# One more pair of row tiles by Strassen's seven products, and a new order of the work around it

### Which function is being tuned?

```python
# x: 32 x 64 x 1024, seen as 2048 rows of 1024
h = einsum('bct,bcd->bdt', x, cond_w[subjects]) + cond_b[subjects]      # 64 x 64 mix per batch entry
p = softmax(h @ centroids.T / 0.1);  hits = p > 0.01                    # 64 clusters
query_sel = any(hits, axis=1);  cluster_sel = any(hits, axis=0)
row_sel = cluster_sel[assignments]
dense = h @ ffn_w.T + ffn_b                                             # 2048 x 1024 x 1024, f32
out = x + where(query_sel[:, None] & row_sel[None, :], dense, 0)
```

### Which lines change?

Pair 4 moves from the plain pairs to the Strassen pairs, between pairs 2 and 5, so 49 Strassen products and four plain ones are left. The parts of tiles 10 and 11 are written after the third and the fourth plain product, those of tiles 12 and 13 without a wait for plain products. ScalarE writes the upper parts of tiles 14 and 15 around the scores of pair 6, copies the scores of pair 2 ahead of the upper part of tile 7, and rounds T1, T2, T3 and T4 at other places. GpSimd takes the lower part of tile 10. VectorE's parks of pair 4 go, and its differences and splits of weights stand at other places. TensorE does the mixes of tiles 12 to 15 with the scores of pair 5 among them, and the count of hits and its spread come after P5 of pair 6 and P5 of pair 7, not after P1 and P2 of pair 7.

```diff
-PLAIN = [3, 4]
-PAIR_ORDER = [6, 7, 0, 1, 2, 5]
+PLAIN = [3]
+PAIR_ORDER = [6, 7, 0, 1, 2, 4, 5]
...
-for _s, _t in ((0, 1), (1, 2), (2, 5)):
+for _s, _t in ((0, 1), (1, 2), (2, 4), (4, 5)):
...
+PARTS_FREE = {10: 3, 11: 4}
...
-PARKED_LATE = {0: [("D21", 3), ("D22", 3)], 1: [("D11", 4), ("D12", 4)], 2: [("D21", 4), ("D22", 4)]}
+PARKED_LATE = {0: [("D21", 3), ("D22", 3)]}
...
-PLAIN_PRODUCTS = [(b, PLAIN[0]) for b in ("D11", "D21", "D12", "D22")] + [(b, PLAIN[1]) for b in ("D12", "D22", "D11", "D21")]
+PLAIN_PRODUCTS = [(b, PLAIN[0]) for b in ("D11", "D21", "D12", "D22")]
...
@@ GpSimd
-            pool.wait_ge(y_lo_even, 6)
+            lower(pool, 10, y_lo_even)
             lower(pool, 12, y_lo_even)
             lower(pool, 14, y_lo_even)
...
             make_s1(7)
             lower_left(("P5", 7))
+            lower_left(("P6", 6))
             make_s3(7)
             make_s2(7)
-            lower_left(("P6", 6))
             lower_left(("P6", 7))
...
@@ -569,9 +566,9 @@
             def upper(i):
                 act.wait_ge(y_kept, i + 1)
-                if i in (10, 12):
-                    act.wait_ge(plain_done, 4 if i == 10 else 8)
+                if i in PARTS_FREE:
+                    act.wait_ge(plain_done, PARTS_FREE[i])
                 act.activation(y_hi[i // 2 % 2][:, i % 2, :, :], y_all[:, i, :, :], ACT.Copy).then_inc(y_hi_ready, 1)
             def scores_from_psum(n):
@@ -614,15 +611,17 @@
             upper(2)
             upper(3)
             for i in range(4, 10):
-                if i % 2 == 0:
+                if i in (4, 6):
                     scores_from_psum(i // 2 - 2)
-                else:
+                elif i % 2:
                     exponentials(i // 2 - 2)
                 if i == 6:
                     act.wait_ge(w_loaded["B11"], 16)
                     round_w("B11", 0)
                     round_w("B11", 1)
                 if i == 7:
+                    scores_from_psum(2)
                     act.wait_ge(w_loaded["B21"], 16)
                     round_w("B21", 0)
                 if i == 8:
@@ -644,20 +643,20 @@
             exponentials(4)
             upper(10)
             upper(11)
+            act.wait_ge(w_diff["T1"], 2)
+            round_w("T1", 0)
+            upper(12)
+            round_w("T1", 1)
+            upper(13)
             scores_from_psum(5)
             exponentials(5)
-            act.wait_ge(plain_done, 6)
-            act.wait_ge(w_diff["T1"], 2)
-            round_w("T1", 0)
-            round_w("T1", 1)
+            upper(14)
+            scores_from_psum(6)
+            upper(15)
             act.wait_ge(w_diff["T2"], 2)
             round_w("T2", 0)
             round_w("T2", 1)
-            upper(12)
-            upper(13)
-            upper(14)
-            upper(15)
             def upper_left(product):
                 p, s = product
@@ -669,24 +668,23 @@
                     act.wait_ge(product_done, FREED_BY[product] + 1)
                 act.activation(left_parts(product)[0], left_source(product), ACT.Copy).then_inc(left_hi, 1)
-            scores_from_psum(6)
             upper_left(("P5", 6))
             exponentials(6)
             scores_from_psum(7)
-            exponentials(7)
             upper_left(("P5", 7))
             upper_left(("P6", 6))
+            exponentials(7)
             upper_left(("P6", 7))
             act.wait_ge(product_done, AT["P2", 7] + 1)
             act.wait_ge(w_diff["T3"], 2)
             round_w("T3", 0)
             round_w("T3", 1)
+            upper_left(("P1", 0))
+            upper_left(("P2", 0))
             act.wait_ge(w_diff["T4"], 2)
             round_w("T4", 0)
             round_w("T4", 1)
-            upper_left(("P1", 0))
-            upper_left(("P2", 0))
             for product in SPLITS[SPLIT_AT["P2", 0] + 1:]:
                 upper_left(product)
@@ -890,44 +888,39 @@
             park("D12", 3)
             diff_w("T3", "B22", "B12", 0, ["=T1", "B12"])
             diff_w("T3", "B22", "B12", 1, ["=T1", "B12"])
+            diff_w("T2", "B22", "T1", 0, ["=T3", "B22"])
             park("D22", 3)
-            lower(dve, 10, y_lo_even)
+            diff_w("T2", "B22", "T1", 1, ["=T3", "B22"])
             lower(dve, 11, y_lo_odd)
-            diff_w("T2", "B22", "T1", 0, ["=T3", "B22"])
-            diff_w("T2", "B22", "T1", 1, ["=T3", "B22"])
-            park("D12", 4)
             add_cond_bias(12)
-            diff_w("T4", "B21", "T2", 0, ["B21"])
-            centre(5)
-            diff_w("T4", "B21", "T2", 1, ["B21"])
-            find_hits(5)
-            park("D22", 4)
             add_cond_bias(13)
-            split_w(dve, "T1", 0)
-            split_w(dve, "T1", 1)
-            park("D11", 4)
-            split_w(dve, "T2", 0)
-            split_w(dve, "T2", 1)
-            park("D21", 4)
             dve.wait_ge(parked_ready, 4 * len(PLAIN))
             dve.tensor_tensor(ffn_bias[:, BANK:2 * BANK], ffn_bias[:, BANK:2 * BANK], ffn_bias[:, 0:BANK],
                               ALU.subtract).then_inc(bias_diff, 1)
             lower(dve, 13, y_lo_odd)
+            diff_w("T4", "B21", "T2", 0, ["B21"])
+            centre(5)
             add_cond_bias(14)
             add_cond_bias(15)
+            find_hits(5)
             lower(dve, 15, y_lo_odd)
+            split_w(dve, "T1", 0)
+            split_w(dve, "T1", 1)
             centre(6)
             find_hits(6)
+            take_e1(6)
+            sum_c11(6)
+            split_w(dve, "T2", 0)
             centre(7)
             find_hits(7)
+            diff_w("T4", "B21", "T2", 1, ["B21"])
+            split_w(dve, "T2", 1)
+            take_e1(7)
+            sum_c11(7)
+            dve.wait_ge(counted, 1)
+            dve.tensor_scalar(hit_any[:, :], ps_score_t[0:K, 0:1].to_broadcast([K, P]), 0.0, None, ALU.is_gt).then_inc(any_ready, 1)
             dve.wait_ge(hits_ready, PAIRS)
             dve.tensor_reduce(query_bits[:, :], hits[:, :, :], AX.X, ALU.max, negate=True).then_inc(masks_ready, 1)
-            take_e1(6)
-            sum_c11(6)
-            dve.wait_ge(counted, 1)
-            dve.tensor_scalar(hit_any[:, :], ps_score_t[0:K, 0:1].to_broadcast([K, P]), 0.0, None, ALU.is_gt).then_inc(any_ready, 1)
-            take_e1(7)
-            sum_c11(7)
             for h, bank in enumerate((ps_score, ps_score_t)):
                 dve.wait_ge(spread, h + 1)
                 dve.tensor_scalar(row_bits[:, h * BANK:(h + 1) * BANK], bank[:, :], 0.0, -1.0,
@@ -1136,34 +1131,32 @@
             mix_next(11)
             plain_product("D12", 3)
             plain_product("D22", 3)
-            plain_product("D12", 4)
             mix_next(12)
+            mix_next(13)
             score(5)
-            plain_product("D22", 4)
-            turn_scores(5)
-            mix_next(13)
-            plain_product("D11", 4)
-            plain_product("D21", 4)
             mix_next(14)
             mix_next(15)
+            turn_scores(5)
             score(6)
             whole_product("P1", 6)
             turn_scores(6)
+            whole_product("P2", 6)
             score(7)
-            whole_product("P2", 6)
+            whole_product("P1", 7)
             turn_scores(7)
-            whole_product("P1", 7)
+            whole_product("P2", 7)
+            whole_product("P5", 6)
             pe.wait_ge(hits_ready, PAIRS)
             for i in range(TILES):
                 mm = pe.matmul(ps_score_t[0:K, 0:1], hits[:, i, :], ones_col[:, :], start=(i == 0), stop=(i == TILES - 1))
             mm.then_inc(counted, 1)
-            whole_product("P2", 7)
+            whole_product("P5", 7)
             pe.wait_ge(any_ready, 1)
             pe.wait_ge(assign_ready, 1)
             for h, bank in enumerate((ps_score, ps_score_t)):
                 pe.matmul(bank[:, :], hit_any[:, :], one_hot_assign[:, h * BANK:(h + 1) * BANK],
                           start=True, stop=True).then_inc(spread, 1)
-            for p, s in PRODUCTS[4:-1]:
+            for p, s in PRODUCTS[6:-1]:
                 whole_product(p, s)
             p, s = PRODUCTS[-1]
             operands_ready(p, s)
```

More of the change, by code:

```diff
@@ L399, in _ @@
             store("C12", 7)
-            for s, t in ((0, 1), (1, 2), (2, 5)):
+            for s, t in ((0, 1), (1, 2), (2, 4), (4, 5)):
                 load_c22(s)
                 if t != 5:
-                    load_c11(2 if t == 1 else 5)
+                    load_c11(PAIR_ORDER[PAIR_ORDER.index(t) + 1])
                 store("C11", t)
@@ L406, in _ @@
                 load_c12(s)
[L407 to L410, removed]
+                if s == 0:
+                    store_parked("D21", 3)
                 store("C22", s)
                 store("C21", s)
-                store_parked(*second)
-                if t != 5:
-                    load_parked(*PARKED_LATE[t][1])
+                if s == 0:
+                    store_parked("D22", 3)
                 store("C12", s)
@@ L426, in _ @@
```

(25 more changed lines are left out.)

### Where does the old version spend its time?

How to read it: one execution, slowest core, us unless ns; L and a number is a source line. 1 busy time by engine, 2 the same in 40 slices (tenths; PEclk the granted TensorE clock), 3 DMA queues, 4 the chain that set the end, 5 groups by cost and what they waited for, 6 DMA issues and landing times.

```text
span 226.0 us, 3193 instructions
## 1 busy us (share of the span) xinstructions
PE 216.3 (96%) x1164; PEld 185.9 (82%) x1164; DVE 165.8 (73%) x224; ACT 65.7 (29%) x100; POOL 124.6 (55%) x91
## 2 busy tenths in 40 slices
PE   8899998999999999978999999999999999999992
PEld 7689998898888988877868888888888888888882
DVE  7178999998459447585379599958986588569573
ACT  2434573651003034133237222222222222222100
POOL 1059336400000000048985999989997997997415
PEclk9699999999999999999999999999999999999999
DMA  5996989920000000010201201884476248126513
GB/s 176 326 342 166 388 335 387 368 81 0 0 0 1 3 0 0 0 49 0 93 3 52 87 0 46 278 288 181 141 249 218 77 141 279 61 70 229 201 59 139
DMA packets 17182, 31.15 MB, mean 138 GB/s; under 512 B 4176, under 2 KB 4432, under 8 KB 17168
## 3 DMA queue, kind: packets, MB, share of 16 engines
q1 hardware_dynamic: 15552, 27.28, 35.4%
q10 hardware_dynamic: 1616, 3.69, 4.6%
HBM read 22.57 MB, written 8.39 MB: 137 GB/s over the span
## 4 chain that ended last, share of the span: by engine, by line
PE 80%; DVE 10%; issue 3%; ACT 2%; POOL 2%; DMA 1%; POOLq 1%; DVEq 0%; ACTq 0%
PE bank L1096 48%; PE bank L1081 19%; PE bank L1012 6%; PE ps_score_t L1031 4%; DVE y_all L728 4%; DVE y_lo L434 2%; ACT y_hi L575 2%; PE ps_score L1042 1%; DMA y_all<-x_dram 1%; DVE bias_rows L720 1%; POOL y_lo L434 1%; DVE hits L740 1%; POOLq L106 1%; POOL y_all L554 1%; DVE mix_w L707 1%
## 5 line engine op out<-in xcount | busy, mean ns | idle before, releaser
L434 POOL TENSOR_TENSOR y_lo<-y_all,y_hi 128x1024 fp32r<-128x1024 f32 x7 | 16.6, 2378 | 77.5 <-ACT y_hi L575 77.5
L458 POOL TENSOR_TENSOR y_lo<-y_all,y_hi 128x512 fp32r<-128x512 f32 x32 | 46.1, 1445 | 10.5 <-ACT y_hi L670 10.2
L670 ACT ACTIVATE y_hi<-y_all 128x512 fp32r<-128x512 f32 x32 | 20.2, 632 | 63.3 <-PE bank L1096 59.8
L1096 PE MATMUL bank<-t_hi,y_hi 128*128 128x512 f32 x96 | 37.5, 390 | 0.0
L1096 PE MATMUL bank<-t_lo,y_hi 128*128 128x512 f32 x96 | 37.3, 389 | 0.0
L1096 PE MATMUL bank<-t_hi,y_lo 128*128 128x512 f32 x96 | 37.3, 389 | 0.0
L1012 PE MATMUL bank<-mix_w,y_all 128*128 128x128 f32 x256 | 32.8, 286 | 1.3 <-issue 0.8
L1012 PEld LDWEIGHTS bank<-mix_w,y_all 128*128 128x128 f32 x256 | 31.5, 201 | 2.0 <-issue 1.1
L575 ACT ACTIVATE y_hi<-y_all 128x1024 fp32r<-128x1024 f32 x16 | 16.7, 1057 | 43.4 <-DVE y_all L728 23.1
L1096 PE MATMUL bank<-B_hi,y_hi 128*128 128x512 f32 (+1 forms) x72 | 27.8, 387 | 0.0
L1096 PE MATMUL bank<-B_lo,y_hi 128*128 128x512 f32 (+1 forms) x72 | 27.6, 384 | 0.0
(11 more groups left out here) (112 smaller groups left out, 379.0 us busy)
## 6 DMA issues: line engine op xcount, KB each, us to landing
out_dram<-y_all SPq DMA_DIRECT2D x25, 256.0 KB, 2.8
y_all<-x_dram SPq DMA_DIRECT2D x11, 512.0 KB, 9.5
y_all<-x_dram SPq DMA_DIRECT2D x19, 256.0 KB, 3.0
b_raw<-ffn_w_dram SPq DMA_DIRECT2D x4, 1024.0 KB, 7.2
y_all<-x_dram ACTq DMA_DIRECT2D x4, 512.0 KB, 4.9
more<-x_dram SPq DMA_DIRECT2D x7, 256.0 KB, 3.3
x_parked<-x_dram SPq DMA_DIRECT2D x4, 256.0 KB, 4.8
mix_w<-x_dram SPq DMA_DIRECT2D x3, 256.0 KB, 2.5
```

The costliest lines, as they stand in the source:

```text
L434: eng.tensor_tensor(y_lo[i // 2 % 2][:, k, :, :], y_all[:, i, :, :], y_hi[i // 2 % 2][:, k, :, :].bitcast(F32), ALU.subtract).then_inc(sig ...
L458: pool.tensor_tensor(lo, left_source(product), hi.bitcast(F32), ALU.subtract).then_inc(left_lo, 1)
L670: act.activation(left_parts(product)[0], left_source(product), ACT.Copy).then_inc(left_hi, 1)
L1096: mm = pe.matmul(bank[:, columns], a[:, c, :], b[:, c, columns], start=(c == 0 and m == 0), stop=(c == HC - 1 and m == 2))
```

### What were the times without the change?

| What | Before |
|---|---|
| time of the profiled execution | 227.74 us |
| its span | 226.0 us |
| mean granted TensorE clock | 0.992 |
| TensorE (PE) busy | 216.3 us, 96% |
| VectorE (DVE) busy | 165.8 us, 73% |
| GpSimd (POOL) busy | 124.6 us, 55% |
| ScalarE (ACT) busy | 65.7 us, 29% |
| chain that ended last | PE 80%, DVE 10%, issue 3%, ACT 2%, POOL 2%, DMA 1% |

### What was predicted before the run?

TensorE, busy 96% of the span, was taken to bound the kernel. The terms 2.7 + 1.9 - 0.8 = 3.8 us off 228.7 gave 224.9 us; the forecast was 224.8 us, range 222.9 to 227.0 us, faster 0.88.

### Did it help?

Change in run time: +1.4%.

With the change the kernel takes 231.2 us (median of four runs, 230.21 to 233.07) against 228.25 us before (four runs here); the ratio is 1.0138 with a 95% interval of 1.0084 to 1.0191. It is slower by about 3 us where 224.8 us was forecast.

A forecast was written before the change was run, and what follows sets the result against it.

The forecast's parts named there:

- Twelve matmuls less, 2.7 us: Pair 4 on TensorE: a Strassen pair takes 84 matmuls, a plain one 96; 12 x 0.227 = 2.7 us saved.
- Two waits for scores, 1.9 us, would go: TensorE's sixth and seventh scores waited 1.28 and 0.58 us for parts of tiles 12 to 15; most should go.
- within half a microsecond: Fifth and sixth scores would get their parts within half a microsecond of when TensorE wants them.
- One or two such stretches cost 0.5 to 1.5 us of new waiting: VectorE lower parts, 67 to 95 us: 2.62 us beside GpSimd, 1.18 alone; one or two cost 0.5 to 1.5 us.
- a bank freed later: The bank of the first upper-left block is freed later, costing perhaps 0.2 us.
- without gaps until about 85 us: VectorE, followed instruction by instruction, would work without gaps from 67 to about 85 us.
- Later GpSimd has less to do per pair, and the end is unchanged: After the 67 to 95 us stretch: less GpSimd work per pair, same kernel end; no time counted.
- The strongest way to the other side: Stretched lower parts delay score, upper part, next mix; TensorE stalls some 6 us between 67 and 95; 230 us; slower 0.05.

### Why was the prediction wrong?

**The main cause.** Making pair 4 a Strassen pair took 21.8 us of plain products out of the stretch in which VectorE makes weight differences, lower parts and hits, and GpSimd, which rested there before (no instruction from 62 to 96 us), now works for 18.64 of the same 34 us. VectorE's instructions that read two operands from SBUF stood still until GpSimd's running instruction ended (`find_hits`, which takes 0.29 us alone, took 2.30 us), so its queue fell behind and TensorE waited for its steps. The weight differences, the weight splits and `find_hits`, 24 instructions of unchanged size, took 37.9 us in place of 27.5. With three of GpSimd's lower parts and nearly all its sums for pairs 6 and 7 cut to a few columns they took 26.4 us, TensorE waited for nothing from 60 us to the end of the last P7, and the kernel took 224.39 us in place of 231.2. With VectorE's splits of T1 to T4 and the differences for T4 cut instead, and GpSimd at full size, it took 225.61 us. So it is the two queues at work together that cost the time, neither by itself.

The Trainium skill, "SBUF — State Buffer", section "Who interferes with whom", states that a VectorE instruction with two SBUF inputs contends with a GpSimd instruction that reads SBUF. The same page of the Trainium skill, section "Summary: rules for kernel authors", has it that the second of the two to issue fully blocks until the first finishes. The trace agrees: `find_hits` of pair 5 lasted 2.30 us beside GpSimd's lower part of tile 14 and ended 0.15 us behind it, and those of pairs 6 and 7 lasted 1.42 us each beside GpSimd's sums and 0.29 us where GpSimd's instructions were cut.

**Twelve matmuls less, 2.7 us: right.** The rate stayed 0.227 us. With GpSimd cut short, the stretch from the plain block D12 to P7 of the last pair took 154.89 us against 159.67 us before the change, and 155.08 us follow from the saved matmuls (2.73 us) and the two old waits for scores (1.86 us).

**Two waits for scores, 1.9 us, would go: half of it.** The scores of pairs 5, 6 and 7 waited 0.36, 0.19 and 0.38 us after the change, 0.93 us in all; that those of pairs 5 and 6 would be within half a microsecond was right. With GpSimd cut none of them waited, so all of it was to be had.

**"One or two such stretches cost 0.5 to 1.5 us of new waiting": the step that failed.** The prediction had read that a lower part on VectorE takes 2.62 us when GpSimd works too, in place of 1.18 us, but it charged that to one or two instructions, and took less for them (0.8 us) than the middle of its own terms (0.5 to 1.5 us, and 0.2 us for a bank freed later). After the change it held for VectorE's other instructions with both operands in SBUF too, at whatever size, where GpSimd was already at work: seven of the eight splits of T1 to T4 took 1.6 to 2.35 us in place of 1.2, and the last three `find_hits` 2.30, 1.42 and 1.42 us. The new waiting, with the slower restarts, is 162.19 - 154.89 = 7.3 us over the same stretch, where 0.8 us was put into the sum. The forecast had VectorE without gaps until about 85 us; it was still busy for 22.32 of the 23 us from 107 to 130 us. The waits also stood at other places than forecast: less at the scores than at the steps that come later in VectorE's queue, 0.80 us for the hits, 1.30 us for `hit_any` and 0.45 us for the first masked block. VectorE was busy 64.07 of the 68 us from 62 to 130 us, against 44.38 us before and 55.48 us with GpSimd cut.

**"Later GpSimd has less to do per pair, and the end is unchanged": partly.** From 129 us to the end of the last P7 TensorE ran without a wait. Ahead of that, GpSimd idled 4.28 us for the mask of a parked block that VectorE now makes behind the splits of T4, and TensorE waited 0.30 and 0.92 us for GpSimd's lower parts. Making the two masks earlier cut the idle time to 0.63 us, but the kernel took 230.69 us, no clear difference, as other waits of 0.62 and 0.81 us came in. From the end of that P7 to the end of the span 10.55 us passed, against 9.82 us before; with GpSimd cut it was 10.54 us and with VectorE cut 10.53 us, so the 0.7 us does not go with the waits. What makes it was not tried.

**The strongest way to the other side had the right cause, but not its course.** It named stretched lower parts that hold up the scores one after the other, some 6 us of stalls between 67 and 95 us and a time of 230 us; slower was given a chance of 0.05. The stretching was right, but only 1.47 us of the 5.24 us of waiting fell into that window, at the scores; the rest came from 98 us on, behind stretched hits and splits and for two lower parts of GpSimd. That its time came near the 231.2 us measured is in part luck. That most of TensorE's waiting is VectorE's lag is shown from the other side too: 24 extra matmuls, 5.45 us of work, ahead of the scores of pair 6 raised the time by only 1.8 us, to 232.98 us, and the waits behind them for scores, hits and `hit_any` vanished.

### What carries over to other kernels?

Work that is taken off the limiting engine was also the time in which other engines caught up: before it is removed, add up what they must still do in the shorter stretch. Where VectorE's instructions have both operands in SBUF and GpSimd works on SBUF at the same time, add their times together instead of laying them side by side. When a duration doubles in one row of a profile, look for the condition and ask of every instruction that meets it whether it would double too.

### What did the runs show of the hardware that was not expected?

- The blocked time is booked as busy. Two VectorE instructions of 128x16 elements took 1.27 and 0.16 us within 1.2 us of each other; the first began beside a running GpSimd instruction and ended with it. So VectorE's 64.07 us busy from 62 to 130 us was partly standing still.
- It works both ways: with GpSimd's sums cut to 128x16, most took 0.22 us, but one that began beside VectorE's split of T1 took 1.20 us.
- A VectorE addition that reads one of its two operands from a PSUM bank kept its time beside GpSimd: one took 0.68 us from 102.14 us on, within a lower part of GpSimd that ran from 101.87 to 103.35 us, and the mean of its kind was 682 ns before and 684 ns after. The splits, with both operands in SBUF, went from 1407 to 1986 ns.
